# One transformer block on one core: first pass regrouped, norms moved to GpSimd, start and tail reordered

## What was changed

In the first pass the 128-column group moves from the part of the 384-column group to that of the 256-column group. `normed` of the six middle norms goes from VectorE to GpSimd, right behind the Newton steps there, and the output projection of batches 0 to 2 comes one part later. GpSimd makes every second mask of batches 0 and 1; VectorE makes all eight of batch 2, in step 36. The identity is added to the expert weights in eight pieces, not in one operation. ScalarE places both halves of pair 1. The first fetch of the stacks is split (pairs 2 and 3, then 4 to 7). There are more filler matmuls. In the tail the expert feeds of batch 2 come later (from step 37), its way back goes through `v_bank`, and the last batch's experts get a bank each, from which VectorE picks rows by a predicated copy.

```diff
-    FILL_START, FILL_NORM, FILL_AFTER, FILL_PLACE = 8, 2, {"norm1": 3, "key": 2}, 2
+    FILL_START, FILL_NORM, FILL_AFTER, FILL_PLACE = 12, 5, {"norm1": 3, "key": 2}, 3
+    FILL_BACK = 2
-    ASTEP = [[(3, 512, 0)], [(2, 384, 0), (0, 128, 384)], [(1, 256, 0)]]
+    ASTEP = [[(3, 512, 0)], [(2, 384, 0)], [(1, 256, 0), (0, 128, 256)]]
-            (5, 2): [("attn", 1)], (6, 1): [("outproj", 1)],
-            (7, 0): [("expert_back", 2)]}
+            (5, 2): [("attn", 1)], (6, 2): [("outproj", 1)], (7, 0): [("expert_back", 2)]}
+    SIDE_LAST = {(8 * B, 0): [("gate", B - 2)], (8 * B, 2): [("gate_onehot", B - 2)], (8 * B + 1, 2): [("ew_rows", 0)],
+                 (8 * B + 5, 2): [("attn", B - 1)], (8 * B + 6, 1): [("outproj", B - 1)],
+                 (8 * B + 8, 0): [("norm2", B - 1)], (8 * B + 8, 1): [("gate", B - 1)]}
-    FEED_LAST = {(4, 1): 0, (4, 2): 1, (5, 1): 2, (6, 0): 3, (6, 2): 4, (7, 0): 5, (7, 1): 6, (7, 2): 7}
-    BY_POOL = {(b, e) for b in range(B - 1) for e in ([4, 7] if b < B - 2 else [4, 5, 6, 7])}
+    FEED_LAST = {(5, 0): 0, (5, 1): 1, (5, 2): 2, (6, 1): 3, (6, 2): 4, (7, 0): 5, (7, 1): 6, (7, 2): 7}
+    MASK_LAST = {(8 * B + 4, 0): range(0, 4), (8 * B + 4, 2): range(4, 8)}
+    BY_POOL = {(b, e) for b in range(B - 2) for e in range(1, E, 2)}
...
@@ newton_steps, on GpSimd
-                last.then_inc(rstd_ready, 1)
+                    link(last)
+                name, b = NORMS[n]
+                src = x_sb[:, b, :, :] if name == "norm1" else x1[:, b % 2, :, :]
+                pool.wait_ge(side_filled, USE[NORMS[n - 1]] + 1)
+                for t in range(TT):
+                    last = nc.gpsimd.tensor_scalar(normed[:, t, :], src[:, t, :], meanvar[:, t, 0:1],
+                                                   rstd[:, t:t + 1], ALU.subtract, ALU.mult)
+                last.then_inc(norm_done, 1)
...
-                    if (g, k) == (1, 0):
+                    if k == 1 and 5 <= g < 5 + E:
-                        nc.gpsimd.tensor_tensor(ew_sb[:, :, :], ew_in[:, :, :],
-                                                ident_sb[:, :].unsqueeze(1).broadcast_to([128, E, 128]), ALU.add)\
+                        nc.gpsimd.tensor_tensor(ew_sb[:, g - 5, :], ew_in[:, g - 5, :], ident_sb[:, :], ALU.add)\
...
@@ TensorE, behind the last step
-            for i in range(2 * TT):
-                nc.tensor.matmul(ALL_BANKS[i][:, :], h2T[:, (B - 1) % 2, 128 * t:128 * t + 128],
-                                 ew_gated[:, 4 * half:4 * half + 4, :].rearrange("p e d -> p (e d)"), ...
+                if (g, k) == BACK_LAST:
+                    turned(v_bank, lambda t: backT[:, 128 * t:128 * t + 128], ident_sb[:, :]).then_inc(back_filled, 1)
+                    keep_clock(FILL_BACK, a_bank[0])
+            for e in range(E):
+                for t in range(TT):
+                    last = nc.tensor.matmul(ALL_BANKS[e][:, 128 * t:128 * t + 128],
+                                            h2T[:, (B - 1) % 2, 128 * t:128 * t + 128], ew_gated[:, e, :], ...
+                last.then_inc(all_filled, 1)
...
@@ VectorE, behind the last step: 32 scalar_tensor_tensor of 128x128 are replaced by
+            for e in range(E):
+                dve.wait_ge(all_filled, e + 1)
+                if e == 0:
+                    nc.vector.tensor_copy(picked[:, :, :], got).then_inc(selected, 1)
+                else:
+                    nc.vector.copy_predicated(picked[:, :, :], choice[:, :, e:e + 1].bitcast(i32).broadcast_to([128, TT, D]), got)
+            for first in range(0, TT, 2):
+                nc.vector.tensor_tensor(final[:, first:first + 2, :], picked[:, first:first + 2, :],
+                                        x1[:, (B - 1) % 2, first:first + 2, :], ALU.add).then_inc(final_added, 1)
```

More of the change, by code:

```diff
@@ L94, in adaln_block @@
     LAST_VALUE = (len(VALUES) - 1, VALUES[-1][-1][0])
+    BACK_LAST = (8 * B + 8, 0)
     def value_step(g, k):
@@ L116, in tasks @@
             found.append(("maxima", g // 2 - 1))
+        if g >= 8 * B:
+            return found + SIDE_LAST.get((g, k), [])
         for name, ahead in SIDE.get((g % 8, k), []):
             b = g // 8 - ahead
-            if b == B - 1 and name == "gate_onehot" or b >= B - 2 and name == "expert_back":
-                continue
             if 0 <= b < B and not (ahead == -1 and b == 0):
                 found.append((name, b))
-        if (g, k) == (8 * B + 8, 1):
-            found.append(("expert_back", B - 2))
         return found
     PLACES = [(-1, 0)] + [(g, k) for g in range(LAST) for k in range(3)]
-    BY_DVE = {"heads_back", "outproj", "gate", "expert_back"}
+    BY_DVE = {"ew_rows", "heads_back", "outproj", "gate", "expert_back"}
     USES = [t for p in PLACES for t in tasks(*p)]
@@ L218, in adaln_block @@
         chosen = sb("chosen", [128, E, T], bf16)
-        masked = sb("masked", [D, 4, T])
+        masked = sb("masked", [D, E, T])
         result = sb("result", [128, TT, D])
+        picked = sb("picked", [128, TT, D])
+        final = sb("final", [128, TT, D])
         scratch = nc.dram_tensor("parts_scratch", [B, 2, 128, NPROD, T], bf16).ap()
@@ L269, in adaln_block @@
         wo_ready = sem("wo_ready")
-        ew_ready = sem("ew_ready")
         all_filled = sem("all_filled")
         selected = sem("selected")
+        back_filled = sem("back_filled")
+        back_added = sem("back_added")
+        final_added = sem("final_added")
         rsqrt_begun = sem("rsqrt_begun")
-        rstd_ready = sem("rstd_ready")
         norm_done = sem("norm_done")
@@ L280, in adaln_block @@
         parts_stored = [sem(f"parts_stored{i}") for i in range(2)]
+        stacked_early = sem("stacked_early")
         stacked = [sem(f"stacked{i}") for i in range(2)]
@@ L308, in masked_count @@
             n = MASKS[pool].index((b, e))
-            return (masked_by_pool if pool else masked_by_dve), n + 1, n % 2 + 2 * pool
+            return (masked_by_pool if pool else masked_by_dve), n + 1, (e if b == B - 2 else n % 2 + 2 * pool)
         def fed_before(b, e):
+            if b == B - 2:
+                return E * b
             mine = MASKS[(b, e) in BY_POOL]
@@ L350, in fetch_parts @@
                 sp.wait_ge(parts_stored[s], 16 * len(RUNS) * (b + 1))
[L351 to L357, removed]
+                for first, n, sem in ((EARLY, EARLY, stacked_early), (2 * EARLY, PAIRS - 2 * EARLY, stacked[0])) \
+                        if b == 0 else ((0, PAIRS, stacked[b % 2]),):
+                    for par in range(2):
+                        at = R_HALF * par
+                        src = scratch[b, s, 64 * par + DH * first:64 * par + DH * (first + n)]
+                        sp.dma_start(st[at:at + R_HEAD, first * T:(first + n) * T]
+                                     .rearrange("r (j t) -> r j t", t=T), src.rearrange("(j d) n t -> (d n) j t", d=DH))\
+                          .then_inc(sem, 16)
             rows(0)
@@ L405, in _ @@
                         sp.dma_start(out[n].rearrange("(t p) d -> p t d", p=128), result[:, :, :]).then_inc(stored, 16)
+                if (g, k) == BACK_LAST:
+                    sp.wait_ge(back_added, 1)
+                    sp.dma_start(out[B - 2].rearrange("(t p) d -> p t d", p=128), result[:, :, :]).then_inc(stored, 16)
             for first in range(0, TT, 2):
-                sp.wait_ge(selected, 4 * TT + 4 * first + 8)
+                sp.wait_ge(final_added, first // 2 + 1)
                 sp.dma_start(out[B - 1].rearrange("(t p) d -> p t d", p=128)[:, first:first + 2, :],
-                             result[:, first:first + 2, :]).then_inc(stored, 16)
+                             final[:, first:first + 2, :]).then_inc(stored, 16)
             sp.wait_ge(stored, 16 * (B + 1))
@@ L430, in newton_steps @@
                     last = nc.gpsimd.tensor_tensor(rstd[:, :], rstd[:, :], newton[:, :], ALU.mult)
-                    if step < 2:
-                        link(last)
-                last.then_inc(rstd_ready, 1)
+                    link(last)
[6 more added lines that the diff above has]
+                last.then_inc(norm_done, 1)
             def split(s, b):
@@ L508, in feed_expert @@
                 if e == 0:
-                    pe.wait_ge(experts_ready, 1)
+                    pe.wait_ge(experts_ready, E)
                     if b >= 1:
                         pe.wait_ge(e_emptied, b)
-                    else:
-                        pe.wait_ge(ew_ready, 1)
                 nc.tensor.matmul(e_bank[:, :], ew_sb[:, e, :], masked[:, at, :], start=(e == 0),
@@ L524, in task @@
                     pe.wait_ge(loaded_identb, 16)
+                if name == "ew_rows":
+                    last = nc.tensor.matmul(side[:, 0:D], gates[:, 1, B - 1:B].broadcast_to([D, 128]), ident_sb[:, :],
+                                            start=True, stop=True)
                 if name == "norm1" or name == "norm2":
@@ L583, in ready_a @@
                 if g < EARLY and k == 0:
```

(103 more changed lines are left out.)

4 lines of the change are left out of this document (2 added, 2 removed).

## What the kernel has to compute

```python
mod = (silu(c) @ wmod).reshape(4, 6, 1, -1)          # sa, ca, ga, sb, cb, gb; |ga|, |gb| at least 0.25
h = layernorm(x) * (1 + ca) + sa
q, k, v = (heads(h @ W.T) for W in (Wq, Wk, Wv))
s = q @ k.T / sqrt(8) - abs(i - j) * slope[head]      # causal
x = x + ga * (softmax(s) @ v).merged @ Wo.T
h = layernorm(x) * (1 + cb) + sb
chosen = argmax(h @ gate_w.T)                         # one of 8 experts for each row
x = x + gb * (h + h @ expert_w[chosen].T)
```

## The kernel as it stood

| what | value |
|---|---|
| median of three runs | 261.74 us |
| the profiled execution | 261.02 us, span 258.9 us, mean granted clock 0.913 |
| TensorE matmul busy | 207.7 us (80%) |
| VectorE busy | 191.5 us (74%) |
| ScalarE busy | 133.8 us (52%) |
| GpSimd busy | 87.1 us (34%) |
| the chain that ended last | TensorE 50%, VectorE 22%, ScalarE 11% |
| one part of `normed` on VectorE (L898) | 0.34 us, 32 of them |
| one mask on VectorE (L1019), on GpSimd (L478) | 0.889 us, 1.214 us |
| one `e_bank` feed of two passes (L515), in the chain | 0.86 to 1.23 us |
| `neg_max` (L963) in the chain at 34.63 us, and at 114.04 us | 2.07 us, 0.18 us |

### Its profile

One profiled execution on the slowest core, in us unless ns is written; L12 is line 12 of the kernel. 1 busy time (PEld: TensorE's weight loads), 2 busy tenths in 40 slices (PEclk: granted clock), 3 DMA queues, 4 the chain that ended last, 5 costly groups with the idle time before them and its releaser, 6 DMA issues.

```text
span 258.9 us, 6353 instructions
## 1 busy us (share of the span) xinstructions
PE 207.7 (80%) x2171; PEld 107.6 (42%) x2171; DVE 191.5 (74%) x816; ACT 133.8 (52%) x269; POOL 87.1 (34%) x169
## 2 busy tenths in 40 slices
PE   5684969699788878686899998789998878884891
PEld 1431422345344344453444545545445444441640
DVE  1758696968997867689989687999997860428366
ACT  7133011658667866356686564597565659610200
POOL 1001134713352861244338732423313333603000
PEclk9679597858999997898899999999999999999689
DMA  5929990697000266600403963104000011200011
GB/s 165 185 102 258 214 127 4 178 192 122 4 3 4 106 125 176 90 3 3 165 3 124 185 142 45 43 5 166 2 4 0 4 44 76 92 0 0 3 41 41
DMA packets 16591, 20.99 MB, mean 81 GB/s; under 512 B 1816, under 2 KB 13488, under 8 KB 16048
## 3 DMA queue, kind: packets, MB, share of 16 engines
q1 hardware_dynamic: 16560, 20.59, 34.3%
HBM read 13.08 MB, written 7.36 MB: 79 GB/s over the span
## 4 chain that ended last, share of the span: by engine, by line
PE 50%; DVE 22%; ACT 11%; issue 9%; DMA 4%; POOL 1%; SPq 1%; DVEq 0%; ACTq 0%
PE v_bank L668 11%; PE b_bank L627 8%; PE e_bank L515 7%; DVE scored L951 7%; PE side L501 6%; ACT probs L803 5%; PE a_bank L617 4%; DVE normed L898 3%; PE side L537 2%; DMA q_stack<-maxT 2%; DMA parts_scratch<-parts 2%; PE side L565 2%; PE side L560 2%; PE side L542 2%; DVE stats L865 2%
## 5 line engine op out<-in xcount | busy, mean ns | idle before, releaser
L951 DVE CUSTOM_DVE_ANT_0 scored<-a_bank,causal_sb 128x512 bf16<-128x512 f32 (+3 forms) x256 | 111.4, 487 | 24.0 <-PE a_bank L617 23.1
L803 ACT ACTIVATE probs<-b_bank 128x512 f32<-128x512 f32 x178 | 84.9, 524 | 34.8 <-PE b_bank L627 34.1
L627 PE MATMUL b_bank<-q_stack,k_stack 63*128 63x128 bf16 (+2 forms) x414 | 56.3, 254 | 17.7 <-DVE maxima L951 10.0
L617 PE MATMUL a_bank<-k_stack,q_stack 54*128 54x512 bf16 (+3 forms) x256 | 60.4, 325 | 6.7 <-DVE maxima L951 5.9
L457 POOL TENSOR_SCALAR_AFFINE_SELECT probs<-probs 128x512 f32<-128x512 f32 x64 | 39.3, 636 | 68.3 <-ACT probs L803 68.3
L668 PE MATMUL v_bank<-probs,v_aug 128*32 128x128 f32 (+1 forms) x1024 | 53.1, 317 | 0.1
L627 PEld LDWEIGHTS b_bank<-q_stack,k_stack 63*128 63x128 bf16 (+1 forms) x414 | 25.8, 98 | 55.0 <-ACT probs L803 30.9
L668 PEld LDWEIGHTS v_bank<-probs,v_aug 128*32 128x32 f32 x1024 | 24.0, 111 | 13.8 <-issue 7.9
L515 PE MATMUL e_bank<-masked,ew_sb 128*128 128x512 f32 x48 | 26.4, 635 | 1.1 <-DVE masked L1019 0.6
L617 PEld LDWEIGHTS a_bank<-k_stack,q_stack 54*128 54x128 bf16 x256 | 18.9, 97 | 15.3 <-DVE maxima L951 8.9
L951 DVE DVE_READ_ACCUMULATOR2_ANT maxima<- 128x1 f32 x256 | 21.2, 83 | 0.0
(11 more groups left out here) (127 smaller groups left out, 254.1 us busy)
## 6 DMA issues: line engine op xcount, KB each, us to landing
parts_scratch<-parts SPq DMA_DIRECT2D x8, 384.0 KB, 2.9
chosen<-onehot_scratch SPq DMA_DIRECT2D x3, 1024.0 KB, 4.3
q_stack<-parts_scratch SPq DMA_DIRECT2D x6, 384.0 KB, 5.7
k_stack<-parts_scratch SPq DMA_DIRECT2D x6, 384.0 KB, 5.7
parts_scratch<-parts SPq DMA_DIRECT2D x8, 256.0 KB, 3.5
parts_scratch<-parts SPq DMA_DIRECT2D x8, 128.0 KB, 4.1
q_stack<-maxT SPq DMA_DIRECT2D x64, 2.0 KB
out<-result SPq DMA_DIRECT2D x3, 256.0 KB, 2.5
```

What stands on the lines that cost most here:

```text
L617: return nc.tensor.matmul(a_bank[(6 * g + 2 * k + h) % AB][:, at:at + keys], q_stack[b % 2][lo:lo + R_MAX, q0:q0 + 128], k_stack[b % 2][lo ...
L627: return nc.tensor.matmul(bank_of_b(6 * g + 2 * k + h)[:, at:at + cols], k_stack[b % 2][lo:hi, k0:k0 + 128], q_stack[b % 2][lo:hi, q0:q0 + ...
L803: nc.scalar.activation(probs[:, u % 2, 2 * (g % 2) + par, P_AT[k]:P_AT[k] + WIDTH[k]], bank_of_b(n)[:, 0:WIDTH[k]], ACT.Exp).then_inc(b_em ...
L951: last = nc.vector.tensor_tensor_reduce(out=scored[:, n % 4, at:at + keys], in0=a_bank[n % AB][:, at:at + keys], in1=causal_sb[:, T - keys:T],
```

## A guess before measuring

The prediction took a chain through VectorE at the start, TensorE and VectorE both nearly 90% busy in the middle, and selection at the end as limits: 261.7 - 4 - 1 - 6, about 250.5 us, range 245 to 257 us.

## Measured

The edit cost 5.8% of the run time.

The changed kernel takes 276.91 us, the median of four runs (276.5 to 277.62), against 262.65 us for the kernel before in the runs set beside it: a ratio of 1.058, with a 95% interval of 1.0487 to 1.0673.

The account below looks back on a forecast made before the run.

Parts of the forecast that it names:

- moving 11.7 us of work off VectorE gives 1 to 2 us in the middle: Middle, TensorE and VectorE both nearly 90% busy: six norms and four masks leave VectorE, for a gain of 1 to 2 us.
- the second norm has one part less between the output projection and its transposes, and the wait grows: Middle: transposes that already waited get one part less of slack, set against the gain from VectorE's lighter load.
- the case against the forecast: TensorE stalls 2 us in three batches, unpaired group costs 64 x 0.1 us, start and end gain half: about 269 us.
- the moved 128-column group of the first pass, alone in its part, costs up to 64 x 0.1 us: Middle: without an equal group of the second pass beside it, TensorE's interleaved work grows; 64 x 0.1 us at worst.
- The start: Start of the kernel: placing of pair 1, GpSimd's identity addition and gated expert weights together gain about 4 us.
- the long GpSimd addition: Start: `neg_max` lasts 2.07 us, elsewhere 0.18, during GpSimd's identity addition; cutting up and moving the addition gains 1.9 us.
- the late placing of pair 1: Start: VectorE places pair 1 behind the next norm's statistics (0.69 + 0.61 us); ScalarE placing it earlier gains 1.3 us.
- the additional fillers: Start: more filler matmuls may give back some of the 4 us gain; no size given.
- The end: End: later feeds, batch 2's way back, shorter selection and no masks on GpSimd in the norm gain 6 us together.
- the selection behind the experts: End: 1.95 + 1.89 us behind the last expert matmul become one predicated copy and two additions, about 1.3 us.
- The narrow matmuls: End: the 6 us gain assumes the 32 narrow expert matmuls take no longer than the eight wide ones.

## Review

### Why the prediction was wrong

**The main cause.** The time rose to 276.9 us because TensorE, which takes its tasks in program order, had to wait for work that the change had given to GpSimd: 9.8 us for the second norms of batches 0 to 2 and 8.0 us for masks in the middle of the kernel. Behind these waits its clock stood at half for 5 to 15 us at a time (around the second norm of batch 0 it had fallen before the wait, and it stood at 0.50 from 105 to 120 us also in the kernel with both moves undone). With the masks of batches 0 and 1, the norms and the place of the output projection put back, and all else left changed, the kernel took 252.97 us, 0.971 of the time before (0.956 to 0.986). Those parts cost 23.9 us; the rest of the change is together a gain.

**About half of the loss is the clock.** With fourteen matmuls that compute nothing put into each of the five long waits, and no work of any other engine moved, the kernel took 263.79 us, 13.1 us less. GpSimd takes as long to the mask of expert 1 as without them (5.82 against 5.80 us from its first operation on the query); what changes is what comes behind the wait. In the unfilled kernel the first expert feed behind such a wait took 2.08 us at a granted clock of 0.50 (1.2 GHz), in the filled one 1.02 us at 1.00 (2.4 GHz). The other 10.8 us, between 263.79 and 252.97 us, are the waits themselves and what else moving the work costs; these runs do not part them further, and as the two runs were made at different times, the halves are rough. The Trainium skill's page "TensorE: Matmul & The Clock Gate" (Part 1) says that an idle TensorE falls to 1.2 GHz and that work brings it back. The stretches here agree on the fall, 0.50 behind each of the long waits, and with the fillers 1.00; the return came late, with 0.50 still in stretches in which TensorE was busy for 5.00 of 5 us.

**Step: moving 11.7 us of work off VectorE gives 1 to 2 us in the middle.** This step failed. It read equal busy shares of TensorE and VectorE (near 90% of a stretch) as two joint limits, so that less work on one should help. The count was off too: VectorE makes 16 of the 24 masks before and after, since four that leave batches 0 and 1 come back in batch 2, so only the norms' 24 x 0.34 us leave it for good. VectorE's busy time did fall, by 13.8 us in all, and its idle time ahead of the first-pass maxima rose from 23.1 to 54.5 us: with TensorE stopped it had no scores to work on. Even with both moves undone no gain shows in the middle (192.4 us against 190.3 us before). What counted was not how much work the engines had but when each result was due. GpSimd had room on average (34% busy before, 38% after), and none between the output projection and the second norm, or between the query's split and the mask of expert 1.

**Step: the second norm has one part less between the output projection and its transposes, and the wait grows; in the case against the forecast, 2 us in each of three batches.** The mechanism was right; its size was wrong. The wait is 9.8 us over three norms, 3.3 us each, and with the clock behind it the norms cost 15.5 us (261.42 us with norms and projection put back). Two terms were missing. `normed` on GpSimd takes 4 x 0.79 us where VectorE took 4 x 0.34 us; the prediction counted VectorE's saving and never priced the same work on GpSimd. And the half clock followed. Putting the projection alone one part earlier gave 271.93 us, 5.0 us back; about 10 us are left for the engine, a rough figure from runs of different times. GpSimd took 2.3 times as long as VectorE for `normed` (0.792 against 0.342 us) and 1.7 times for a mask (1.154 against 0.686 us, medians). For a float32 addition of two tensors the page "GPSIMD Engine Reference" of the Trainium skill (section 3.1) gives a ratio of 1.96, which lies between the two.

**The step that was left out: where the new masks stand.** The prediction took the masks only as 0.889 us each off VectorE. GpSimd had made the masks of experts 4 and 7. That of expert 4, too, stood behind the splitting of a projection (at 144.67 us), but TensorE takes it four parts after that projection; the new ones of experts 1 and 3 are due two parts after the query and the key. In batch 0 three splitting operations of 1.16 us, two selects and the mask of expert 1 take 5.80 us, and TensorE waited 3.7 and 3.6 us for the masks of experts 1 and 3. With the old choice of masks for batches 0 and 1 the kernel took 264.2 us: 12.7 us against waits of 8.0 us. The half clock delays the next projection, and with it the next split and mask: with the waits filled the second split came 10.25 us behind the first, and 12.63 us without.

**Step: the moved 128-column group of the first pass, alone in its part, costs up to 64 x 0.1 us.** It costs nothing that shows: with the old groups the changed kernel took 276.63 us. The long waits could hide a small cost, and no run shows the 0.1 us.

**Steps whose numbers held, in part by luck.** The start was put at 4 us and gained 6.2; the long GpSimd addition and the late placing of pair 1 left the chain as forecast. But 1.06 us of the lead was there before either, at a granted clock of 0.93 and not 0.72 from 10 to 20 us, while the forecast had the additional fillers down as a possible cost. The end was put at 6 us and gained 4.7: the selection behind the experts fell from 3.84 us to 0.74 + 0.42 us and a second half addition. The narrow matmuls took 7.26 us in all against 7.46 us, but at a clock of 1.00 throughout, where the first wide ones ran at 0.50; at the same clock they took a little longer (0.89 to 0.93 against 0.86 us for the same columns). The forecast left out that the eight masks of batch 2 now stand on VectorE at the end, six of them in the chain (3.70 us). No run takes the parts of the start or of the end back one at a time, so what each is worth stays open. The forecast of 250.5 us was near that of the change without its two GpSimd moves, 252.97 us.

### What to carry to other kernels

Before giving work to an engine with a low busy share, lay the new duration between the release of its input and the place in program order where the result is taken, with all that stands ahead of it on that engine: here a mask of 1.15 us came 5.80 us after the first split. Price a stop of TensorE at more than its length: the half clock behind it doubled the next matmuls, and the moves that brought 17.8 us of waits cost 23.9 us. Where a wait cannot be removed, matmuls that compute nothing into a free bank are a cheap test of how much of it is clock (13.1 us here), and a partial repair.

### What the runs showed of the hardware

- Behind TensorE's long waits the granted clock was 0.50 also in stretches in which TensorE was busy throughout (5.00 of 5 us, 110 to 115 and 180 to 185 us). With fourteen fillers in each wait it was 1.00 behind all five, as from 130 to 140 and from 170 to 180 us. It was 0.50 from 115 to 120 us, behind a wait of 2.07 us for VectorE that had no fillers.
- `normed` on GpSimd, a two-operation `tensor_scalar` of 128x128 in float32, took 792 ns with hardly any spread (790 to 795 ns), against 339 to 346 ns on VectorE before.
- A predicated copy of 128x512 from the matmul banks took 0.73 us on VectorE, less than the 0.89 to 0.93 us that TensorE needed to fill the next bank, so VectorE kept up and only the last copy stood behind the matmuls.
